# Cross-attention of a Perceiver layer: scores in four 32-row groups of keys, probabilities transposed by DVE

**Trace summary.** How to read it: one execution, slowest core, us unless ns; L and a number is a source line. 1 busy time by engine, 2 the same in 40 slices (tenths; PEclk the granted TensorE clock), 3 DMA queues, 4 the chain that set the end, 5 groups by cost and what they waited for, 6 DMA issues and landing times.

```text
span 595.5 us, 9043 instructions
## 1 busy us (share of the span) xinstructions
PE 535.7 (90%) x3183; PEld 380.3 (64%) x3183; DVE 418.5 (70%) x685; ACT 371.6 (62%) x635; POOL 20.3 (3%) x40
## 2 busy tenths in 40 slices
PE   5879999999999999959995688988599999999994
PEld 2436565555656565637984466776478888888883
DVE  2476464655556474776878757798789988998993
ACT  3535656555555656563647744787387877887872
POOL 2060000000000000000000000000100000000000
PEclk9989999999999999998996799999699999999998
DMA  8956676666758494022550021229758789887001
GB/s 321 359 212 246 249 274 235 266 251 242 280 213 308 185 337 156 1 99 113 218 207 1 1 84 58 94 82 374 299 211 333 271 315 352 321 319 276 2 0 38
DMA packets 34124, 122.13 MB, mean 205 GB/s; under 512 B 2609, under 2 KB 2609, under 8 KB 29490
## 3 DMA queue, kind: packets, MB, share of 16 engines
q1 hardware_dynamic: 31906, 113.93, 50.5%
q0 software_dynamic: 1904, 7.34, 3.3%
q10 hardware_dynamic: 288, 0.52, 0.3%
HBM read 121.26 MB, written 0.52 MB: 205 GB/s over the span
## 4 chain that ended last, share of the span: by engine, by line
PE 79%; DVE 12%; ACT 6%; issue 2%; DMA 1%; SPq 0%; DVEq 0%; ACTq 0%
PE bank L412 14%; PE score_banks L863 14%; PE bank L896 8%; PE bank L467 7%; PE score_banks L434 7%; PE score_banks L446 4%; PE bank L446 3%; PE score_banks L579 3%; PE bank L422 2%; PE score_banks L625 2%; PE score_banks L823 2%; PE score_banks L720 2%; PE score_banks L744 1%; DVE w_split L1568 1%; ACT arena L1095 1%
## 5 line engine op out<-in xcount | busy, mean ns | idle before, releaser
L1439 DVE TENSOR_TENSOR w_split<-arena,w_split 128x1024 fp32r<-128x1024 f32 x96 | 114.3, 1221 | 6.7 <-ACT w_split L1050 4.4
L1050 ACT ACTIVATE w_split<-arena 128x1024 fp32r<-128x1024 f32 x96 | 100.7, 1060 | 14.8 <-PE score_banks L863 10.5
L412 PE MATMUL bank<-arena,wi_sb 128*64 128x512 f32 (+1 forms) x400 | 90.8, 594 | 6.3 <-DMA arena<-in_ctxT 6.0
L863 PE MATMUL score_banks<-w_split,xg 128*128 128x512 f32 x384 | 88.7, 390 | 1.4 <-ACT xg L1215 1.4
L945 ACT ACTIVATE probs<-score_banks,small 128x1024 f32<-128x1024 f32 (+1 forms) x50 | 54.8, 1096 | 46.7 <-DVE small L1320 45.2
L863 PEld LDWEIGHTS score_banks<-w_split,xg 128*128 128x128 f32 x384 | 71.8, 188 | 17.0 <-ACT xg L1215 1.7
L1309 DVE COPY probsT<-score_banks 128x512 f32<-128x512 f32 x25 | 17.3, 691 | 87.5 <-PE score_banks L446 87.5
L1316 DVE TENSOR_REDUCE small<-score_banks 128x1 f32<-128x1024 f32 (+1 forms) x50 | 60.0, 1202 | 9.3 <-PE score_banks L434 9.3
L412 PEld LDWEIGHTS bank<-arena,wi_sb 128*64 128x64 f32 x400 | 28.9, 140 | 52.2 <-issue 47.9
L896 PE MATMUL bank<-w_split,hidT 128*128 128x512 f32 x192 | 45.7, 394 | 1.1 <-DVE hidT L1691 1.1
L434 PE MATMUL score_banks<-w_split,hidT 64*128 64x512 f32 (+1 forms) x300 | 42.0, 413 | 1.0 <-DVE hidT L1370 1.0
(11 more groups left out here) (266 smaller groups left out, 876.4 us busy)
## 6 DMA issues: line engine op xcount, KB each, us to landing
arena<-in_ctxT SPq DMA_DIRECT2D x24, 2048.0 KB, 7.3
arena<-in_w12T SPq DMA_DIRECT2D x32, 1024.0 KB, 6.1
arena<-in_w3T SPq DMA_DIRECT2D x16, 1024.0 KB, 5.4
arena<-in_fKT SPq DMA_DIRECT2D x4, 1024.0 KB, 7.9
arena<-in_fV SPq DMA_DIRECT2D x4, 1024.0 KB, 5.0
arena<-in_Wo SPq DMA_DIRECT2D x1, 2048.0 KB, 15.3
arena<-in_ctxT SPq DMA_DIRECT2D x4, 256.0 KB, 5.3
arena<-in_kKT POOLq DMA_DIRECT2D x1, 1024.0 KB, 10.8
```

The source lines that it names most:

```text
L412: last = pe.matmul(kp_bank[DH * h:DH * (h + 1), 0:half], wi_sb[:, k, :], ctx_buf[:, b, k, h * half:(h + 1) * half], start=(k == 0), stop=( ...
L863: last = pe.matmul(SB[2 * half + h], lhs[:, k, :], w[:, part, 512 * h:512 * (h + 1)], start=(k == 0 and n == 0), stop=(k == KC - 1 and n = ...
L1050: act.activation(w_split[:, i % 4, 0, :], raw, ACT.Copy).then_inc(part_high, 1)
L1439: return dve.tensor_tensor(w_split[:, i % 4, 1, :], raw, w_split[:, i % 4, 0, :].bitcast(F32), ALU.subtract)
```

**Starting point.**

- time, median of 3 (lowest to highest): 597.7 us (596.75 to 599.67)
- profiled execution: time / span: 597.32 us / 595.5 us
- busy share of the span: PE, PE weight load: 90%, 64%
- busy share: DVE, ACT, POOL: 70%, 62%, 3%
- chain that ended last: PE, DVE, ACT: 79%, 12%, 6%
- 60 to 150 us: PE, DVE, ACT busy: 90.0, 50.3, 52.2 us
- 60 to 150 us: granted clock, DMA: 1.00, 249 GB/s

**Task.**

```python
qp = layernorm(x) @ wi             # 256 x 64
kp = vp = ctx @ wi                 # 25088 x 64
attn = softmax(qp @ kp.T / 8)      # 256 x 25088
head = qp + attn @ vp
x = x + tile(head, 16) @ Wo + bo
```

**Patch.** A step (superstep) now has 2048 tokens, with a last one of 512. The scores of 32 queries by 256 keys are one plain fp32 matmul; four such, for four groups of keys, fill the 128 partitions of a PSUM bank, and the two key halves go to two banks. So a partition holds a quarter of the keys of a query: DVE joins the maxima of the four groups by copies and minima across partitions, and the sums are joined once at the end. Half of the queries use all four score banks at a time. DVE transposes the probabilities in SBUF in 32 x 32 blocks, two tiles of 512 columns in one instruction, in a layout that the product with the values reads directly. The keys are not split. POOL takes over the running denominators and places the fade factors; the weights that POOL's queue loaded are loaded by SP's. The first projection now has 1024 tokens.

```diff
...
-            def scores(s, half, before=None):
-
+            def scores(u, par, st, blocks=2, half=HALF):
+
+                pe.wait_ge(k_full_done, 2 * u + blocks)
+                group = half // 4
+                groups = k_full[par][:, 0:blocks, 0:half].rearrange("p b (j i w) -> p b j i w", i=4, w=32)
+                for p in range(2):
+                    if not (isinstance(u, int) and u == 0 and st == 0):
+                        pe.wait_ge(probs_ready, 8 * u + 4 * st - 2 + 2 * p)
+                    for q in range(2):
+                        qb = 4 * st + 2 * p + q
+                        for i in range(4):
+                            for h in range(2):
+                                rows = slice(DH * h, DH * (h + 1))
+                                last = pe.matmul(score_banks[32 * i:32 * (i + 1), 2 * p + h, 256 * q:256 * q + blocks * group],
+                                                 q_scaled[rows, 32 * qb:32 * (qb + 1)],
+                                                 groups[rows, :, :, i, :], start=True, stop=True)
+                    last.then_inc(scores_ready, 1)
...
+            def pv(u, par, part, blocks=2, half=HALF):
+
+                pe.wait_ge(probs_turned, 4 * u + 4)
+                pe.wait_ge(v_done, 2 * u + blocks)
+                if not isinstance(u, int) or u >= 1:
+                    pe.wait_ge(o_out, u)
+                nt = half // P
+                for j in range(nt):
+                    for h in range(2):
+                        block = (h * blocks + part) * nt + j
+                        last = pe.matmul(of_bank[DH * h:DH * (h + 1), 0:T], v_rows[par][:, part, j * P + DH * h:j * P + DH * (h + 1)],
+                                         xprobsT[par][:, :, 32 * block:32 * (block + 1)], start=(part == 0 and j == 0),
+                                         stop=(part == blocks - 1 and j == nt - 1))
+                if part == blocks - 1:
+                    last.then_inc(o_ready, 1)
+
...
+            def superstep(u, par):
+
+                scores(u, par, 0)
+                if not isinstance(u, int) or u >= 2:
+                    turn_o(u - 2)
+                next_keys(u + 1, 0)
+                pv(u - 1, 1 - par, 0)
+                scores(u, par, 1)
+                next_keys(u + 1, 1)
+                pv(u - 1, 1 - par, 1)
+                turn_keys(u + 1, 1 - par, 0)
+                turn_keys(u + 1, 1 - par, 1)
...
+            def soft(u, b, st, pairs=range(2), width=256):
+
+                if not isinstance(u, int) or u >= 1:
+                    act.wait_ge(denom_done, u)
+                act.wait_ge(max_ready, 2 * u + st + 1)
+                for p in pairs:
+                    if not isinstance(u, int) or u >= 1:
+                        act.wait_ge(probs_turned, 4 * u - 3 + 2 * st + p)
+                    for q in range(2):
+                        qb = 4 * st + 2 * p + q
+                        act.activation(xprobs[:, qb, 0:2 * width].rearrange("p (h n) -> p h n", h=2),
+                                       score_banks[:, 2 * p:2 * p + 2, 256 * q:256 * q + width], ACT.Exp,
+                                       bias=neg_max[b][:, qb:qb + 1], accum_out=row_sum[:, qb:qb + 1]).then_inc(probs_ready, 1)
...
+            def superstep(u, b):
+
+                soft(u, b, 0)
+                keys_out(u + 1, 1 - b, 0)
+                soft(u, b, 1, (0,))
+                keys_out(u + 1, 1 - b, 1)
+                soft(u, b, 1, (1,))
+                fade_out(u)
+                o_copy(u - 1)
+                values_out(u + 1, 1 - b, 0)
+                values_out(u + 1, 1 - b, 1)
...
+            def chunk_max(u, b, st, blocks=2, half=HALF):
+
+                width = blocks * half // 4
+                cols = slice(4 * st, 4 * st + 4)
+                steps = 16 * u + 8 * st
+                for p in range(2):
+                    dve.wait_ge(scores_ready, 4 * u + 2 * st + p + 1)
+                    banks = score_banks[:, 2 * p:2 * p + 2, :].rearrange("p h (q n) -> p q h n", q=2)
+                    dve.tensor_reduce(neg_chunk[:, 4 * st + 2 * p:4 * st + 2 * p + 2], banks[:, :, :, 0:width], AX.XY, ALU.max,
+                                      negate=True).then_inc(max_steps, 1)
+                dve.wait_ge(max_steps, steps + 2)
+                if isinstance(u, int) and u == 0:
+                    dve.tensor_copy(near[0:64, cols], neg_chunk[64:128, cols]).then_inc(max_steps, 1)
                 else:
...
+                    dve.tensor_tensor(near[0:64, cols], neg_chunk[64:128, cols], neg_max[1 - b][64:128, cols],
+                                      ALU.min).then_inc(max_steps, 1)
+                dve.wait_ge(max_steps, steps + 3)
+                dve.tensor_tensor(nearest[0:64, cols], neg_chunk[0:64, cols], near[0:64, cols], ALU.min).then_inc(max_steps, 1)
+                dve.wait_ge(max_steps, steps + 4)
+                dve.tensor_copy(other[0:32, cols], nearest[32:64, cols]).then_inc(max_steps, 1)
+                dve.wait_ge(max_steps, steps + 5)
+                dve.tensor_tensor(neg_max[b][0:32, cols], nearest[0:32, cols], other[0:32, cols], ALU.min).then_inc(max_steps, 1)
+                dve.wait_ge(max_steps, steps + 6)
+                dve.tensor_copy(neg_max[b][32:64, cols], neg_max[b][0:32, cols]).then_inc(max_steps, 1)
+                dve.wait_ge(max_steps, steps + 7)
+                dve.tensor_copy(neg_max[b][64:128, cols], neg_max[b][0:64, cols]).then_inc(max_steps, 1)
+                dve.wait_ge(max_steps, steps + 8)
+                dve.sem_inc(max_ready, 1)
+            def turn_probs(u, b, st, width=512):
+
+                for p in range(2):
+                    dve.wait_ge(probs_ready, 8 * u + 4 * st + 2 * p + 2)
+                    if not isinstance(u, int) or u >= 2:
+                        dve.wait_ge(o_ready, u - 1)
+                    tiles = slice(4 * st + 2 * p, 4 * st + 2 * p + 2)
+                    dve.transpose(xprobsT[b][:, tiles, 0:width], xprobs[:, tiles, 0:width]).then_inc(probs_turned, 1)
...
+            def superstep(u, b, first_o=False):
+
+                chunk_max(u, b, 0)
+                add_o(u - 2, b, first=first_o)
+                turn_probs(u, b, 0)
+                chunk_max(u, b, 1)
+                delta(u, b)
+                turn_probs(u, b, 1)
...
             last.then_inc(ev("q_ready"), 1)
-            turn_keys(0, HALF0)
+            turn_keys(0, 0, 0)
+            pe.wait_ge(ctx_in[1], 16)
+            kp(1, 1, HALF)
             pe.wait_ge(ev("q_high"), 1)
-            pe.wait_ge(ev("q_split"), 2)
-            scores(0, HALF0)
+            scores(0, 0, 0)
+            turn_keys(0, 0, 1)
+            next_keys(1, 0)
+            scores(0, 0, 1)
...
```

More of the change, by code:

```diff
@@ L68, in perceiver_layer @@
         ctx_buf = arena[:, SLOTS - 2:SLOTS + 2, :].rearrange("p (b h) (k t) -> p b (h k) t", b=2, t=STEP)
+        w_split_at = here()
         w_split = sb("w_split", [P, 4, 2, UNIT // 2], F32R)
+        xg_at = here()
         xg = sb("xg", [P, 2, KC, 2 * P], F32R)
+        hidT_at = here()
         hidT = sb("hidT", [P, 2, HT, P], F32R)
@@ L105, in perceiver_layer, with over @@
         small_used = [0]
-        def over(name, at, shape):
-            return nc.alloc_sbuf_tensor_at(name, shape, F32R, offset=at)
+        def over(name, at, shape, dt=F32R):
+            return nc.alloc_sbuf_tensor_at(name, shape, dt, offset=at)
+        xprobs = over("xprobs", probs_at, [P, QB, STEP // 2], F32)[:]
+        xprobsT = [over(f"xprobsT{i}", w_split_at + (1 - i) * 4 * QB * STEP // 2, [P, QB, STEP // 2], F32)[:] for i in range(2)]
+        k_full = [over(f"k_full{i}", hidT_at + i * 8 * HALF, [P, 2, HALF], F32)[:] for i in range(2)]
+        v_rows = [over(f"v_rows{i}", xg_at + i * 8 * HALF, [P, 2, HALF], F32)[:] for i in range(2)]
         def tiny(n):
@@ L123, in perceiver_layer @@
         warm = tiny(1)
-        neg_chunk = tiny(ST)
-        neg_max = [tiny(ST), tiny(ST)]
-        neg_delta = tiny(ST)
-        fade = [tiny(ST), tiny(ST)]
-        row_sum = tiny(ST)
-        denom = tiny(ST)
+        neg_chunk = tiny(QB)
+        neg_max = [tiny(QB), tiny(QB)]
+        near, nearest, other = tiny(QB), tiny(QB), tiny(QB)
+        neg_delta = tiny(QB)
+        fade_all = tiny(QB)
+        fade = [tiny(ST), tiny(ST)]
+        row_sum = tiny(QB)
+        denom = tiny(QB)
+        spread = tiny(ST)
+        own_quad, own_fade = (tiny(QB).rearrange("p (s i) -> p s i", s=ST) for _ in range(2))
+        half_fade = tiny(QB // 2).rearrange("p (s i) -> p s i", s=ST)
         rdenom = tiny(ST)
@@ L288, in _ @@
             for k in range(KC):
[L289 to L303, removed]
+                sp.dma_start(ctx_buf[:, 0, k, :], ctx_cols[:, k, 0:STEP]).then_inc(ctx_first_in[k], 16)
+            early_units = (("kK", kKT), ("qK", qKT), ("vK", vKT), ("kV", kV), ("qV", qV), ("vV", vV), ("pK", pKT))
+            for n in range(1, STEPS + 1):
+                b, width = n % 2, STEP if n < STEPS else 2 * HALF0
```

(265 more changed lines are left out.)

134 lines of the change are left out of this document (50 added, 84 removed).

**Forecast.** PE was taken to bound the old cross-attention, DVE and ACT the new at 16.6 us per superstep; 32 us saved over twelve, less some 4 us at the start, gave 569 us, with 8 chances in 10 between 550 and 591 us.

**Effect.** Change in run time: -4.8%.

The changed kernel takes 569.25 us (567.33 to 569.73), the kernel before 597.23 us beside it. The ratio is 0.9521, with a 95% interval from 0.9483 to 0.9558, so it is faster by 28.0 us. The profiled execution spans 567.8 us, against 595.5 us.

A forecast was written before the change was run, and what follows sets the result against it.

The forecast's parts named there:

- PE bounded the kernel before, and the transposes came off its path: Cross-attention: PE alone holds the chain of waits; 3.8 us of transposes leave PE, which then needs 14 to 16 us.
- The eight parts of the array: PE's scores: 64 small matmuls may cost 1.7 to 3.5 us if the array's eight parts work together.
- A ring of DVE and ACT: Cross-attention, exponentials of one half of queries to the next: 8.0 us, second half 0.6 us more; superstep 16.6 us.
- a DVE transpose: Between one half's exponentials and the next's: one DVE transpose of 1024 elements, about 1.2 us.
- two reductions: DVE's maxima after its transpose in each half of the queries: two reductions, 2.45 us.
- six small operations: DVE in each half of the queries: six small dependent operations of 0.16 us with hand-offs, 1.2 us.
- four exponentials: ACT in each half of the queries: four exponentials of 512 elements with their sums, 0.7 us each, 2.8 us.
- other hand-offs: Allowance of 0.4 us in each half of the queries, added to the DVE and ACT operations.
- The copy of keys: Second half of the queries: a copy of keys between the exponentials, 0.6 us more.
- the saving of the steady steps: Cross-attention: twelve supersteps take 199 us where 24 steps took 231 us, 32 us saved.
- The start gives 4 us back and the rest of the kernel stays: Kernel start: first scores wait for two 2 MB loads instead of one of 1 MB, some 4 us; the rest unchanged.
- The way to the slower side: DVE transposes fp32 at half speed: superstep some 20.6 us, kernel about 617 us; slower by over 0.5% had chance 0.10.

**Why the prediction was right, and where its parts were off.**

**The main cause.** The kernel is 28.0 us faster because PE's program for 2048 tokens of the cross-attention is shorter: 15.82 us instead of 19.18 us (two steps of 9.59 us), and PE was busy in all of the time from 60 to 150 us, before and after. By starts in the traces, two steps of the kernel before spent 3.60 us on PE's transposes of probabilities and 3.18 us on scores; a superstep (the step of 2048 tokens) spends nothing on the first and 3.77 us on the second. Turning the output once instead of twice (0.37 instead of 0.66 us) and small differences give the rest. This split is read from the two traces; no run put the transposes back on PE. Twelve supersteps save 12 x 3.36 = 40.3 us, and about 12 us of that are lost again at the ends and in one held-up superstep.

**PE bounded the kernel before, and the transposes came off its path: right.** The forecast left 12.2 us for PE without the scores and added 1.7 to 3.5 us for them. The scores took 3.77 us, a little over that range, and the rest 12.07 us, for a sum of 15.84 us within the 14 to 16 us forecast. The eight parts of the array do work together: 64 instructions of 256 columns, each on a 64 x 32 part, take 1.88 us from start to start, 29 ns each, where 16 of 256 columns on 128 x 64 parts take 1.83 us, 114 ns each. That is 3.9 times the rate with four times as many parts. The Trainium skill, "TensorEngine Tiling (Array Packing)", section Available Configurations, lists eight 64 x 32 tiles against two of 128 x 64, and its Key Properties say that tiles run in parallel; the trace agrees, with the 3.9.

**A ring of DVE and ACT would set the superstep, at 16.6 us, just above PE's need: half right.** The ring is the loop of waits that runs from the last exponential of one half of the queries, through a DVE transpose, two reductions, six small operations and four exponentials, to the last exponential of the other half. It is there with the parts that were named, but shorter: the halves take 7.7 and 8.2 us instead of 8.0 and 8.6. DVE gets from the start of its last transpose to the reduction in 1.17 us (1.2 forecast), the two reductions take 2.32 us (2.45), and the four exponentials 2.69 us (2.8). The six small operations take 1.39 us up to the first exponential, where 1.2 us was forecast, but of the 0.4 us that was set aside for other hand-offs only 0.12 us is seen. The copy of keys adds 0.5 us (0.6). So the ring takes 15.8 us, as long as PE's program, and neither binds alone. With the joining of the maxima left out the superstep stayed at 15.79 us and DVE waited for PE; with half of the projection left out it stayed at 15.80 us and PE waited for ACT, busy in 12.88 us of a superstep; with both left out it fell to 14.03 us. What failed here is the length of the ring: it was oversized by 0.8 us per superstep, and the saving of the steady steps was 40.3 us instead of 32 us.

**The start gives 4 us back and the rest of the kernel stays: undersized.** The first scores came at 20.86 us instead of 15.42 us, so the start gave back 5.4 us. Outside the steady steps, from the first scores of the cross-attention to the first key scores of the next stage, the kernel before spent 252.5 - 24 x 9.59 = 22.3 us and the changed one 218.8 - 12 x 15.82 = 29.0 us. These 6.7 us more are two things, less some 0.8 us that the first and last steps took less. The tail from the last step's first scores is 24.1 us instead of 18.4 us (5.7 us). Its trace shows a ring that PE waits for (1.96 and 0.79 us before the last step's scores), eight small DVE operations that join the sums (1.5 us), and a mean granted clock of 0.81, where the kernel before had 1.00; no run took these apart, so their shares stay open. And POOL's sums over Wo lengthen one superstep by 7.6 us: with the sums left out the changed kernel took 561.85 us, 7.4 us less. In the kernel before, the step with the same sums took 15.48 instead of 9.59 us, 5.9 us more (read from its trace; no run left them out there), so the change pays about 1.7 us more for them.

So 569 us was hit by luck, as two errors cancelled: about 8 us more saved in the steady steps, and about 8 us more given back around them (12.1 instead of 4 us).

**The way to the slower side did not occur.** It was that DVE transposes fp32 at half the speed taken. DVE's transpose of 1024 fp32 elements took 1.25 us, about as long as the reduction of that size (1.20 us), and not twice as long.

**What to carry to other kernels.**

When a change takes work off a full engine, add up the longest ring among the other engines too: here it had the same length as PE's program, so shortening either alone left the steady step at 15.8 us, and only shortening both took it to 14.0 us. Gaps in a trace name the waiter, but here neither PE nor DVE's reductions showed a gap that named the other, so it took runs that shorten one, then the other, then both. Large POOL operations between SBUF tensors belong where DVE has few small operations on SBUF tensors in its chain and the chain has time to spare: with one such operation per half instead of six, and so a ring some 1.8 us shorter than PE's program, the same sums held DVE up for 1.4 instead of 5.2 us and did not lengthen the superstep (15.79 us).

**What the runs showed of the hardware that was not expected.**

POOL's elementwise sums held some DVE operations up until they ended. During sums of 4.51, 2.35 and 1.26 us, a DVE minimum of two SBUF inputs and two SBUF copies of four elements took 2.37, 2.20 and 1.12 us instead of 0.16 us, each ending within 0.02 us of the sum's end. The reductions that read PSUM kept their 2.32 us beside the first sum, and with the joining of the maxima left out two DVE transposes kept their 2.58 us beside the second and third (timeline of that run):

```profile
181.27 2.36 POOL L418 TENSOR_TENSOR arena<-arena 128x1024 f32<-128x1024 f32 x1
...
182.84 2.58 DVE L1394 STREAM_TRANSPOSE xprobsT<-xprobs 128x1024 f32<-128x1024 f32 x2 [0.63 <-ACT xprobs L991]
...
183.71 1.29 POOL L420 TENSOR_TENSOR arena<-arena 128x512 f32<-128x512 f32 x1
```

The kernel before paid too: beside the first sum a DVE subtraction took 5.08 us instead of 0.68 us. The two are listed as starting within 0.01 us of each other, too close to tell which came first (timeline of the kernel before):

```profile
30.27 5.08 DVE L1302 TENSOR_TENSOR w_split<-kv,w_split 128x512 fp32r<-128x512 f32 x1
30.28 4.52 POOL L386 TENSOR_TENSOR arena<-arena 128x2048 f32<-128x2048 f32 x1
```

The Trainium skill, "SBUF — State Buffer", section SBUF: two separate sides, says that POOL operations share a port pair with DVE operations that run in a two-port mode or, beside a POOL operation that reads SBUF, have two SBUF inputs, and that whichever starts first holds the pair as an exclusive lock for the whole instruction. The trace agrees in the ends named above.

The stall costs twice: by the wait itself, and by TensorE's clock after it. After PE's idle time of 4.69 us its clock was granted at a mean of 0.73 for the next 11 us, so part of that stretch ran at the lower of its two levels, 1.2 instead of 2.4 GHz (stretches of the changed kernel: busy us of PE, its weight loads, DVE, ACT and POOL, granted clock, DMA share, GB/s):

```profile
130.60:146.40 15.80, 15.80 (x203) 7.60 (x202) 12.07 (x24) 7.83 (x23) 0.96 (x5) 1.00 0.87 331
...
178.00:190.40 12.40, 7.72 (x100) 3.55 (x99) 10.60 (x13) 3.71 (x13) 9.05 (x8) 0.97 0.58 217
190.40:201.50 11.10, 11.09 (x105) 5.08 (x105) 7.76 (x13) 5.77 (x17) 0.39 (x3) 0.73 0.01 1
```

64 score instructions took 3.67 us instead of 1.96 us there. The last of the six small operations began at 188.51 us, 6.17 us after the first instead of 0.96 us; these 5.2 us of stall became 7.6 us of the superstep. By starts, the second half's scores came 4.8 us late (12.33 instead of 7.57 us after the first half's), and PE, though no longer idle, then needed 11.09 instead of 8.27 us to the end of the superstep, 2.8 us more.
